# A value row without the padding column: 129 columns per head instead of 130, in a gathered attention

**Trace summary.** One profiled execution on the slowest core, in us unless ns is written; L12 is line 12 of the kernel. 1 busy time (PEld: TensorE's weight loads), 2 busy tenths in 40 slices (PEclk: granted clock), 3 DMA queues, 4 the chain that ended last, 5 costly groups with the idle time before them and its releaser, 6 DMA issues. The chain is left out here.

```text
span 2102.7 us, 79640 instructions
## 1 busy us (share of the span) xinstructions
PE 1916.6 (91%) x30479; PEld 1529.6 (73%) x30479; DVE 1403.2 (67%) x3299; ACT 1117.4 (53%) x1628; POOL 721.2 (34%) x754
## 2 busy tenths in 40 slices
PE   3895999999999589899878999999999999999995
PEld 1453888888888444445447888888888888888884
DVE  4654544454445266778746788888888888888884
ACT  2662222222222143232227778877887788778873
POOL 1000000000000003999984444444444444444440
PEclk9997999999999789899988999999999999999998
DMA  5004444444443354223248899999999999999981
GB/s 185 0 0 170 155 179 165 150 159 181 159 150 116 88 166 118 86 81 102 79 153 305 291 312 323 311 298 313 324 308 303 312 323 311 297 315 325 306 300 42
DMA packets 162246, 434.27 MB, mean 207 GB/s; under 512 B 58931, under 2 KB 63028, under 8 KB 158070
## 3 DMA queue, kind: packets, MB, share of 16 engines
q0 software_dynamic: 64912, 267.42, 37.0%
q1 hardware_dynamic: 92934, 102.93, 15.3%
q10 hardware_dynamic: 4320, 62.92, 8.3%
HBM read 389.02 MB, written 44.18 MB: 206 GB/s over the span
## 5 line engine op out<-in xcount | busy, mean ns | idle before, releaser
L1785 POOL DMA_INDIRECT gt_kv<-key_value_rows,all_key_at x448 | 447.3, 998 | 517.0 <-PE gt_psO L1886 506.3
L616 PE MATMUL ga_psO<-l_emx,ga_colsT 128*128 128x260 f16 x4096 | 485.6, 274 | 0.0
L1918 ACT ACTIVATE gt_kT<-gt_psK 128x1024 f16<-128x1024 f16 x448 | 458.5, 1023 | 14.8 <-PE gt_psK L1833 13.9
L616 PEld LDWEIGHTS ga_psO<-l_emx,ga_colsT 128*128 128x128 bf16 x4096 | 391.5, 97 | 53.0
L1925 ACT ACTIVATE gt_e<-gt_psS 128x512 f32<-128x512 f32 x544 | 325.3, 598 | 186.1 <-PE gt_psS L1866 157.8
L1866 PEld LDWEIGHTS gt_psS<-gt_q,gt_kT 128*128 128x128 f16 x8704 | 329.9, 98 | 75.7 <-issue 8.5
L2019 DVE TENSOR_TENSOR gt_weight<-gt_e,gt_weight 128x512 f16<-128x512 f32 x544 | 373.9, 687 | 3.9
L1866 PE MATMUL gt_psS<-gt_q,gt_kT 128*128 128x64 f16 x8704 | 345.4, 193 | 6.3 <-issue 6.3
L639 ACT ACTIVATE ga_colsT<-ga_psT 128x768 bf16<-128x768 f32 x192 | 141.5, 739 | 383.4 <-PE ga_psT L599 321.7
L1885 PE MATMUL gt_psO<-gt_kv,gt_weight 128*128 128x65 f16 x4352 | 335.9, 193 | 2.4 <-DVE gt_weight L2019 1.7
L1886 PE MATMUL gt_psO<-gt_kv,gt_weight 128*128 128x64 f16 x4352 | 336.5, 193 | 0.0
(11 more groups left out here) (188 smaller groups left out, 2004.3 us busy)
## 6 DMA issues: line engine op xcount, KB each, us to landing
ga_rows<-in_adj ACTq DMA_DIRECT2D x30, 2048.0 KB
key_value_rows<-pj_row SPq DMA_DIRECT2D x32, 516.0 KB, 3.0
gt_q<-query_tiles SPq DMA_DIRECT2D x128, 128.0 KB
l0v_xm<-in_x SPq DMA_DIRECT2D x8, 1024.0 KB
ga_xt<-in_x SPq DMA_DIRECT2D x32, 256.0 KB
x<-ga_x SPq DMA_DIRECT2D x32, 256.0 KB
pj_h<-x SPq DMA_DIRECT2D x8, 1024.0 KB, 6.6
query_tiles<-pj_query SPq DMA_DIRECT2D x64, 128.0 KB, 2.5
```

The costliest lines, as they stand in the source:

```text
L616: mm = nc.tensor.matmul(psO[:, k, b, 0:sh.GC], colsT[:, k, j * P:(j + 1) * P], emx[:, j, q, b * sh.GC:(b + 1) * sh.GC], start=j == 0 and q ...
L1785: nc.gpsimd.indirect_dma_start(out=kv[:, j, :], out_offset=None, in_=rowD, in_offset=bass.IndirectOffsetOnAxis(ap=key_at[:, T, j:j + 1], a ...
L1918: nc.scalar.activation(kT[:, j % KEYS, :], psK[:, key_bank(j), :], ACT.Copy).then_inc(keys_ready, 1)
```

**Timings so far.**

| | before |
|---|---|
| median of 3 runs | 2103.12 us (2100.88 to 2104.18) |
| profiled execution | 2104.18 us, span 2102.7 us |
| mean granted TensorE clock | 0.964 |
| TensorE matmul busy | 1916.6 us, 91% |
| VectorE busy | 1403.2 us, 67% |
| ScalarE busy | 1117.4 us, 53% |
| GpSimd busy | 721.2 us, 34% |
| gather queue (448 gathers) | 267.42 MB, 37.0% of 16 engines' span |

**Reference program.**

```python
def _L1_gnn_ref(node_matrix, adjacency_matrix, Wks, Wqs, Wvs, Wo):
    n = node_matrix.shape[0]
    kd = Wks.shape[-1]
    eye = jnp.eye(n, dtype=node_matrix.dtype)
    adj = jnp.maximum(adjacency_matrix, eye)
    q = jnp.einsum('nd,hdk->hnk', node_matrix, Wqs)
    k = jnp.einsum('nd,hdk->hnk', node_matrix, Wks)
    v = jnp.einsum('nd,hdk->hnk', node_matrix, Wvs)
    scores = jnp.einsum('hqk,hmk->hqm', q, k) * kd ** (-0.5)
    scores = scores + IDENTITY_BIAS * eye - MASK_VAL * (1.0 - adj)
    att = jax.nn.softmax(scores, axis=-1)
    return jnp.einsum('hqm,hmk,hko->qo', att, v, Wo)

# --- layer 0 (adj_preln) ---
h = jnp.maximum(_layernorm(x, axis=-1), 0.0)
x = x + _L0_gnn_ref(h, adj, L0_gnn_W, L0_gnn_a_origin, L0_gnn_a_dst)
# --- layer 1 (adj_preln) ---
h = jnp.maximum(_layernorm(x, axis=-1), 0.0)
x = x + _L1_gnn_ref(h, adj, L1_gnn_Wks, L1_gnn_Wqs, L1_gnn_Wvs, L1_gnn_Wo)
return x
```

**Patch.** A head's values take `VC = 2 * 64 + 1 = 129` columns of a row instead of `RC = 2 * 64 + 2 = 130`, and their order changes from low, high, two ones to high, one, low. The value part of a row shrinks from 1040 to 1032 columns and the whole row from 2320 to 2312 (float16: 4640 to 4624 bytes). All that writes or reads the values follows: the memset of the ones, the two writes in the projection, and the two matmuls per head.

```diff
@@ class Shapes
         self.VO = 2 * self.D
-        self.RC = 2 * self.dh + 2
-        self.KV = self.VO + self.H * self.RC
+        self.KV = self.VO + self.H * self.VC
         self.RW = self.KV + self.NT * self.BW
@@ project, gpsimd
-            nc.gpsimd.memset(row[:, :, sh.VO:].rearrange("p g (h c) -> p g h c", c=RC)[:, :, :, 2 * dh:], 1.0).then_inc(rows_set, 1)
+            nc.gpsimd.memset(row[:, :, sh.VO:].rearrange("p g (h c) -> p g h c", c=VC)[:, :, :, dh:dh + 1], 1.0).then_inc(rows_set, 1)
@@ project, scalar
-                        nc.scalar.activation(row[:, g, sh.VO:].rearrange("p (h c) -> p h c", c=RC)[:, :, dh:2 * dh],
+                        nc.scalar.activation(row[:, g, sh.VO:].rearrange("p (h c) -> p h c", c=VC)[:, :, 0:dh],
                                              of.rearrange("p (h d) -> p h d", h=H), ACT.Copy, scale=1.0 / W_SCALE).then_inc(hi_ready, 1)
@@ project, vector
-                        to = row[:, n - DC - GT, sh.VO:].rearrange("p (h c) -> p h c", c=RC)
-                        nc.vector.scalar_tensor_tensor(to[:, :, 0:dh], of.rearrange("p (h d) -> p h d", h=H), 1.0 / W_SCALE, to[:, :, dh:2 * dh],
+                        to = row[:, n - DC - GT, sh.VO:].rearrange("p (h c) -> p h c", c=VC)
+                        nc.vector.scalar_tensor_tensor(to[:, :, dh + 1:VC], of.rearrange("p (h d) -> p h d", h=H), 1.0 / W_SCALE, to[:, :, 0:dh],
                                                        ALU.mult, ALU.subtract).then_inc(lo_ready, 1)
@@ gathered_attention, apply
-                    v0 = sh.VO + h * RC
+                    v0 = sh.VO + h * VC
                     of = weight[:, u % WEIGHTS, h].rearrange("p a q -> p (a q)")
-                    nc.tensor.matmul(to, of, kv[:, j, v0 + dh:v0 + dh + OC], start=u == FIRST[half] and h % HB == 0, stop=False, skip_group_check=True)
-                    mm = nc.tensor.matmul(to[:, 0:dh], of, kv[:, j, v0:v0 + dh], start=False, stop=u == LAST[half], skip_group_check=True)
+                    nc.tensor.matmul(to, of, kv[:, j, v0:v0 + OC], start=u == FIRST[half] and h % HB == 0, stop=False, skip_group_check=True)
+                    mm = nc.tensor.matmul(to[:, 0:dh], of, kv[:, j, v0 + OC:v0 + VC], start=False, stop=u == LAST[half], skip_group_check=True)
```

More of the change, by code:

```diff
@@ L1188, in project @@
 def project(nc, sh, x1D, wq, wk, wv, wo, wo16, mv1, qD, rowD, bits, seen, key_at, own_at, fits, c):
-    NT, DC, H, dh, D, RC, N, SL, BW = sh.NT, sh.DC, sh.H, sh.dh, sh.D, sh.RC, sh.N, sh.SL, sh.BW
+    NT, DC, H, dh, D, VC, N, SL, BW = sh.NT, sh.DC, sh.H, sh.dh, sh.D, sh.VC, sh.N, sh.SL, sh.BW
     GT = 4
@@ L1671, in gathered_attention @@
 def gathered_attention(nc, sh, qD, rowD, key_at, own_at, fits, wo16, x1D, out, scale, flag, c):
-    NT, H, dh, D, RC, SL, SA, SF, BW, OWN = sh.NT, sh.H, sh.dh, sh.D, sh.RC, sh.SL, sh.SA, sh.SF, sh.BW, sh.OWN
+    NT, H, dh, D, VC, SL, SA, SF, BW, OWN = sh.NT, sh.H, sh.dh, sh.D, sh.VC, sh.SL, sh.SA, sh.SF, sh.BW, sh.OWN
     OC = dh + 1
```

**After the run.** Change in run time: +0.58%.

The kernel after took 2115.74 us (median of 4 runs, 2113.28 to 2116.49) against 2103.36 us (4 runs, 2100.88 to 2104.18): 12.4 us more, a ratio of 1.0058 with a 95% interval of 1.0045 to 1.0073. The profiled execution took 2114.23 us, its span is 2112.7 us.

A forecast was written before the change was run, and what follows sets the result against it. It took TensorE to bound the kernel from about 1095 us on; gather, smaller rows, projection writes and unchanged matmuls summed to about zero, with no penalty for operand starts, giving 2104 us, between 2097 and 2135.

The forecast's parts named there:

- likeliest case: Whole kernel: no penalty for operand starts, sum of changes about zero, 2104 us; chance 0.57 of staying within 0.2%.
- TensorE sets the pace behind 1095 us: Walk over the gathered keys, to the end: TensorE busy 98.21 of 100 us, VectorE 81.54, ScalarE 78.57.
- The gather, the smaller rows and the two writes of the projection: Rows 0.3% smaller save about 0.25% of DMA engine time nothing waits for; projection writes keep their sizes beside busier TensorE.
- The matmuls and their columns stay: Walk over the gathered keys: TensorE's matmuls and their columns are unchanged, so the sum is about zero.
- The strongest way to slower: Value matmuls: 4352 moving operands begin 2 bytes off a 4-byte boundary and stream slower; 0.36 for slower overall.
- half the rate: Such value operands stream at half rate: 4352 x 26 ns = 113 us more, 2216 us; left open, held less likely than no penalty.
- one extra cycle: Each of the 4352 such value operands costs one extra cycle: 2 to 4 us; left open, held less likely than no penalty.

**Why the prediction was right in its range and wrong in its likeliest case.**

**TensorE sets the pace behind 1095 us: right.** It was busy for 98.2 of 100 us there before and 98.5 after, and the 12.7 us more that its value matmuls took stand against 11.4 us more from the first of them to the end in the same two executions, and 12.4 us between the medians.

**The gather, the smaller rows and the two writes of the projection are worth nothing: right.** The gathers moved 266.50 MB instead of 267.42 and filled 37.1 instead of 37.0% of the DMA engines' span. With the rows padded back to 4640 bytes under the new layout of the heads, the kernel took 2114.33 us, as slow as the change. ScalarE's write of the value rows went from 597 to 606 ns, beside a TensorE that didn't end later for it.

**"The matmuls and their columns stay", so the sum is about zero: this step failed.** Their number and width did stay, and yet the sixteen value matmuls of a step (one slot of 128 gathered rows for one half of a tile's queries) went from 0.48 to 0.52 us, 23.4 ns a step in the mean, 544 times. The likeliest case of 2104 us, no change, was wrong; 2115.74 us is slower by 0.58%. It lies inside the range of 2097 to 2135 us because the range was kept wide on the slow side, with an upper end that follows from neither of the costs that the prediction named (an operand that begins 2 bytes off a 4-byte boundary: 2 to 4 us, or 113 us, which would be 2216 us). The cost that came was not among them, so that the range held is luck as far as the mechanism goes.

**The strongest way to slower, an operand 2 bytes off a 4-byte boundary: rightly held for unlikely, and not the cause.** Such a start was priced at 113 us if the operand streamed at half the rate, or at 2 to 4 us with one extra cycle. When both operands of every head began 2 bytes off, 8704 matmuls instead of 4352, the kernel took 2104.22 us against 2102.23 us, at most 3.2 us more by the interval; and with no such start but the new order of the parts it took 2112.11 us. Half the rate would have left distances of over 50 ns (an estimate from the 56 ns of a 128-column transpose); the highest median in after is 35 ns. The prediction looked at where each operand begins by itself, and not at which operand is issued before it.

**The main cause** is that the change makes memory order and issue order the same. A matmul whose moving operand begins in the same 16 bytes of a partition in which the preceding matmul's operand ended costs TensorE about 4 ns more: 32 to 33 ns to the next start instead of 28 or 29. With columns high, one, low, and the high part issued first, 14 of the 16 value matmuls of a step are such; before, where the low part lay ahead of the high part but was issued behind it, none was. The kernel after with only the two matmuls of each head exchanged, no byte moved, took 2104.43 us, and the fifteen distances between the starts of a step's value matmuls fell from 486 to 455 ns in sum, the value of before. The kernel before with the same exchange became slower, 2109.57 against 2102.30 us, with slow distances at just the twelve operands that begin in their predecessor's last 16 bytes. The same exchange helps one layout and hurts the other, so neither the layout nor the order of issue is the cause by itself. With the queries moved by one column, so that the sixteen score operands, which lay end to end on 16-byte borders, no longer met on them, the loss was 22 us and the fifteen distances of a step of scores rose from 437 to 487 ns.

The net loss of a step, 31 ns in the median of the sum, is less than 14 x 4 ns because before isn't free of slow distances either: of its fifteen, five are at 32 to 35 ns (29 34 29 28 32 28 33 28 29 28 29 35 29 28 33). These come without an operand that begins where its predecessor ended, and what makes them is open. With the exchange the kernel is still 1.0011 of before (1.0002 to 1.0021), about 2 us, although a step's value matmuls are as short as before (520.8 and 520.6 ns in the mean); where these 2 us lie is open too (the profiled execution of this kernel took 2101.16 us, less than the 2104.18 us of the profiled one before, so its trace can't show them). Why a shared 16 bytes slows TensorE is not shown either: the runs give the condition and the price, not the mechanism.

The Trainium skill, page "SBUF — State Buffer", section "Door 1: The DMA port swizzle", gives SBUF lines of 16 bytes. That agrees with the 16 bytes found here: with the columns high, one, one spare, low, the two operands that begin 912 and 1040 bytes behind the first value column, on multiples of 16 and not of 32, were fast (28 and 29 ns), and their neighbours slow. It also has it that consecutive accesses to the same line run at full bandwidth. Taken as a rule for two matmuls one after the other, the shared line would be the cheap case; the distances of 32 to 33 ns with it and 28 to 29 ns without it say the opposite for this use, and the measurement decides.

**What to carry to other kernels.**

Where short matmuls (here 64 and 65 columns, 28 to 33 ns from start to start) set the pace, look at where each moving operand begins against where the one before it ended. Either let the borders fall on multiples of 16 bytes, or issue neighbours in an order that isn't that of their addresses: exchanging two lines took this kernel from 1.0058 to 1.0011 of the time before, 2115.74 to 2104.43 us, with no byte moved. And in such a kernel compare distances between starts, position by position; busy shares (98.2 and 98.5%) and the matmuls' own durations (193 and 194 ns) hide it.

**What the hardware showed that was not expected.**

- The start of a moving operand by itself costs next to nothing: with all value operands 2, 6, 10 or 14 bytes past a 16-byte border, none of them behind its neighbour, most distances stayed at 29 to 30 ns, the fifteen took 461 instead of 455 ns, and the kernel 1.0006 of before (0.9996 to 1.0015).
- An operand that begins in its predecessor's last 16 bytes: mostly 32 to 33 ns to the next start, for 64 and for 65 columns alike, in the value and in the score matmuls; the first such operand of a step has 34 or 35. An operand that ends in the 16 bytes in which its predecessor began has 29 ns.
- The place of the slot made no difference: steps on even and on odd slots of after, whose rows are 4624 bytes apart and so begin 0 or 16 bytes past a multiple of 32, have sums of 484 to 488 ns.
- Four or five distances of fifteen are at 32 to 36 ns where no operand begins in its predecessor's last 16 bytes, in the medians at the operands 1, 4, 6, 11 and 14 of a step before, and at 1, 4, 8 and 12 in after with the low part first. They aren't tied to the operand: before, the slow one at 11 (421 of 544 steps) is replaced by two at 9 and 12 in most other steps, and the sum of the fifteen is 454 to 456 ns in 508 of the 544 steps. What makes them is open.
